# First layer of a four-layer graph network: order of mask and leaky step, row products in column strips, order of TensorE's work

### Which function is being tuned?

```python
h = jnp.maximum(_layernorm(x, axis=-1), 0.0)
x = x + _L0_gnn_ref(h, L0_gnn_W, L0_gnn_a, L0_gnn_beta, adj)
...
def _L0_gnn_ref(x, W, a, beta, mask):
    h = jnp.einsum('bnc,cf->bnf', x, W)
    a1, a2 = (a[:F_, 0], a[F_:, 0])
    s1 = jnp.einsum('bnf,f->bn', h, a1)
    s2 = jnp.einsum('bnf,f->bn', h, a2)
    e = jax.nn.leaky_relu(s1[:, :, None] + s2[:, None, :], negative_slope=ALPHA)
    e = e * mask[None, :, :]
    att = jax.nn.softmax(e, axis=2)
    h_prime = jnp.einsum('bij,bjf->bif', att, h)
    return jax.nn.elu(h_prime + beta * h)
```

### What was edited?

- The mask is multiplied in as the scores leave PSUM; the leaky step is then one VectorE operation, max(0.2 e, e), in place in SBUF. ScalarE's copy times 0.2 is gone.
- `wa` is padded with zeros to 32 columns for each chunk; the two row products go to partitions 0 to 31 and 32 to 63 of pS and are not accumulated. `rows_a` and `rows_b` have 64 rows, with a column of `pick` as scale and the other as bias, and the score product sums over 64 partitions.
- TensorE turns the probabilities graph by graph as each is ready, ahead of the tokens of g+2, and runs the attention of g ahead of the scores and the projection of g+1.
- ScalarE copies probT between the two row copies, and splits the norm and the copies of hw into halves. VectorE takes the maximum ahead of the step `elu` and `combine` ahead of `residual`.

```diff
@@ -28,6 +28,7 @@
+STRIP = 32
@@ -188,7 +189,7 @@
-        leak, e, prob = sb("leak", [128, GB, N]), sb("e", [128, GB, N]), sb("prob", [128, GB, N])
+        e, prob = sb("e", [128, GB, N]), sb("prob", [128, GB, N])
@@ -196,7 +197,7 @@
         u_raw = {k: sb(f"raw_{k}", [128, C, D]) for k in ('u3', 'u5')}
         gated = [(u_raw['u3'], c.u3), (u_raw['u5'], c.u5), (w_raw['w5'], c.w5), (w_raw['w4'], c.w4),
                  (w_raw['w3'], c.w3)]
-        rows_a, rows_b = sb("rows_a", [2, TOK]), sb("rows_b", [2, TOK])
+        rows_a, rows_b = sb("rows_a", [2 * STRIP, TOK]), sb("rows_b", [2 * STRIP, TOK])
         top, total, rtotal = sb("top", [128, GB]), sb("total", [128, GB]), sb("rtotal", [128, GB])
         b_raw = {k: sb(f"raw_{k}", [128, C]) for k in ('w3_b', 'w4_b', 'w5_b', 'u3_b', 'u5_b', 'bq')}
         sb("lead_wide", [128, 56])
...
         def turn_probs(pe, g):
-            pe.wait_ge(prob_ready, g * GB + GB)
             need(pe, probT_ready, g)
             for b in range(GB):
+                pe.wait_ge(prob_ready, g * GB + b + 1)
                 last = pe.transpose(pP[:, b * N:b * N + N], prob[:, b, :], c.ident[:])
             last.then_inc(pt_ready, 1)
 
@@ -353,9 +354,10 @@
             def token_rows(g, p):
 
                 pe.wait_ge(hT_ready, g * C + C)
-                need(pe, lrelu_ready, g)
+                need(pe, e_ready, g)
                 for k in range(C):
-                    last = pe.matmul(pS[0:2, :], c.wa[:, :, k], hT[p][:, k, :], start=(k == 0), stop=(k == C - 1))
+                    last = pe.matmul(pS[k * STRIP:k * STRIP + STRIP, :], c.wa[:, k, :], hT[p][:, k, :],
+                                     start=True, stop=True)
                 last.then_inc(rows_ready, 1)
 
             def scores(g):
@@ -405,22 +407,22 @@
             def body(g, p):
                 if exists(g + 1):
                     token_rows(g + 1, 1 - p)
-                if exists(g + 2):
-                    turn_tokens(g + 2, p)
                 if isinstance(g, int) and g == 0:
                     pe.wait_ge(gated_lo, len(gated))
                 turn_probs(pe, g)
+                if exists(g + 2):
+                    turn_tokens(g + 2, p)
+                attend(pe, g, p)
                 if exists(g + 1):
                     scores(g + 1)
                     project(g + 1, 1 - p)
-                attend(pe, g, p)
 
             pe.wait_ge(ident_ready, 1)
             warm_up(14)
             turn_adjacency()
             warm_up(40)
             turn_tokens(0, 0)
-            pe.wait_ge(wa_ready, 1)
+            pe.wait_ge(wa_ready, 2)
             token_rows(0, 0)
             scores(0)
             project(0, 0)
@@ -429,10 +431,10 @@
             over_groups(pe, body, end=G - 1)
 
         def scalar_program(act):
-            def norm(g, p):
+            def norm(g, p, graphs=range(GB)):
                 act.wait_ge(norm_in.factors_ready, g + 1)
                 need(act, t_ready, (g - 1) * C)
-                for b in range(GB):
+                for b in graphs:
                     i = g * GB + b
                     act.activation(xn[p][:, b, :], c.x[:, bass.ds(i, 1), :].rearrange("p a d -> p (a d)"), ACT.Relu,
                                    bias=c.nmr[:, bass.ds(i, 1)], scale=c.rstd[:, bass.ds(i, 1)]).then_inc(normed, 1)
@@ -443,22 +445,18 @@
                     act.wait_ge(t_ready, g * C + k + 1)
                     act.activation(hT[p][:, k, :], pT[k][:], ACT.Copy).then_inc(hT_ready, 1)
 
-            def take_rows(g):
+            def take_rows(g, which=(0, 1)):
                 act.wait_ge(rows_ready, g + 1)
                 need(act, s_ready, g)
-                for rows, one, other in ((rows_a, 0, 1), (rows_b, 1, 0)):
-                    act.activation(rows[:], pS[0:2, :], ACT.Identity, scale=c.ident[0:2, one:one + 1],
-                                   bias=c.ident[0:2, other:other + 1]).then_inc(rows_taken, 1)
-
-            def take_scores(g):
-                act.wait_ge(s_ready, g + 1)
-                need(act, lrelu_ready, g)
-                act.mul(leak[:].rearrange("p a b -> p (a b)"), pS[:], 0.2).then_inc(leak_ready, 1)
-
-            def take_hw(g, p):
+                for one in which:
+                    other = 1 - one
+                    act.activation((rows_a, rows_b)[one][:], pS[0:2 * STRIP, :], ACT.Identity, scale=c.pick[:, one:one + 1],
+                                   bias=c.pick[:, other:other + 1]).then_inc(rows_taken, 1)
+
+            def take_hw(g, p, halves=(0, 1)):
                 need(act, o_ready, (g - 1) * 2)
                 need(act, bhw_ready, g - 1)
-                for k in range(2):
+                for k in halves:
                     act.wait_ge(w_ready, g * 2 + k + 1)
                     act.activation(hw[p][:, 2 * k:2 * k + 2, :].rearrange("p a b -> p (a b)"), pW[k][:], ACT.Copy
                                    ).then_inc(hw_ready, 1)
@@ -477,32 +475,38 @@
                     act.activation(gated[n][1][0][:].rearrange("p c d -> p (c d)"), turned[n][:], ACT.Copy
                                    ).then_inc(gated_hi, 1)
 
-            def next_norm(g):
+            def next_norm(g, graphs):
 
                 act.wait_ge(t_ready, (G - 1 + g) * C)
                 act.wait_ge(norm_out.factors_ready, g + 1)
-                for b in range(GB):
+                for b in graphs:
                     i = g * GB + b
                     act.activation(gth.h[g][:, b, :], c.x[:, i, :], ACT.Relu, bias=c.nmr[:, i:i + 1],
                                    scale=c.rstd[:, i:i + 1]).then_inc(gth.h_ready, 1)
 
             def body(g, p):
                 if exists(g + 1):
-                    take_rows(g + 1)
+                    take_rows(g + 1, (0,))
+                take_probT(act, g)
+                if exists(g + 1):
+                    take_rows(g + 1, (1,))
                 if exists(g + 2):
                     take_hT(g + 2, p)
-                if exists(g + 1):
-                    take_scores(g + 1)
                 if not isinstance(g, int) or g > 0:
                     elu_exp(act, g - 1)
-                take_probT(act, g)
                 if exists(g + 3):
-                    norm(g + 3, 1 - p)
+                    norm(g + 3, 1 - p, (0, 1))
                 elif g + 3 - G < 2:
-                    next_norm(g + 3 - G)
+                    next_norm(g + 3 - G, (0, 1))
                 if exists(g + 1):
-                    take_hw(g + 1, 1 - p)
+                    take_hw(g + 1, 1 - p, (0,))
+                if exists(g + 3):
+                    norm(g + 3, 1 - p, (2, 3))
+                elif g + 3 - G < 2:
+                    next_norm(g + 3 - G, (2, 3))
+                if exists(g + 1):
                     probs(g + 1)
+                    take_hw(g + 1, 1 - p, (1,))
                 if isinstance(g, int) and g == 1:
                     act.wait_ge(w1_landed, 16)
                     act.activation(c.W1[0][:], w1_raw[:], ACT.Copy).then_inc(w1_hi, 1)
@@ -514,11 +518,11 @@
                                        ).then_inc(bv_wide_ready, 1)
 
             act.wait_ge(transposed, 1)
+            act.wait_ge(picked, 1)
             act.activation(c.adjT[:], pP[:, 0:N], ACT.Copy).then_inc(adjT_ready, 1)
             norm(0, 0)
             take_hT(0, 0)
             take_rows(0)
-            take_scores(0)
             norm(1, 1)
             probs(0)
             take_hT(1, 1)
@@ -558,10 +562,14 @@
             pool.memset(c.eps[:], EPS).then_inc(cleared, 1)
             pool.memset(c.power[:], -0.5).then_inc(cleared, 1)
             pool.memset(c.minus[:], -1.0).then_inc(cleared, 1)
+            pool.memset(c.wa[:], 0.0).then_inc(cleared, 1)
             pool.wait_ge(cleared, 1)
             pool.affine_select(out=c.ident[:], in_=c.ident[:], compare_op=ALU.not_equal, fill=1.0,
                                base=0, pattern=[[-1, N]], channel_multiplier=1).then_inc(ident_ready, 1)
-            pool.wait_ge(cleared, 4)
+            pool.wait_ge(ident_ready, 1)
+            pool.tensor_tensor(c.pick[:], c.ident[0:2 * STRIP, 0:2], c.ident[0:2 * STRIP, STRIP:STRIP + 2], ALU.add
+                               ).then_inc(picked, 1)
+            pool.wait_ge(cleared, 5)
             for g in range(AHEAD):
                 norm_factors(pool, c, norm_in, g)
             pool.wait_ge(w_landed, 3 * 16)
@@ -570,17 +578,19 @@
 
         def vector_program(dve):
             def leaky_scores(g):
-                dve.wait_ge(leak_ready, g + 1)
+                dve.wait_ge(e_ready, g + 1)
+                dve.scalar_tensor_tensor(flat(e[:]), flat(e[:]), 0.2, flat(e[:]), ALU.mult, ALU.max
+                                         ).then_inc(lrelu_ready, 1)
+
+            def mask_scores(g):
+                dve.wait_ge(s_ready, g + 1)
                 need(dve, prob_ready, g * GB)
 
-                dve.tensor_tensor(flat(e[:]), pS[:], flat(leak[:]), ALU.max).then_inc(lrelu_ready, 1)
-
-            def mask_scores(g):
```

(33 more changed lines are left out.)

### What did one profiled run look like?

One profiled execution on the slowest core, in us unless ns is written; L12 is line 12 of the kernel. 1 busy time (PEld: TensorE's weight loads), 2 busy tenths in 40 slices (PEclk: granted clock), 3 DMA queues, 4 the chain that ended last, 5 costly groups with the idle time before them and its releaser, 6 DMA issues.

```text
span 1430.7 us, 28053 instructions
## 1 busy us (share of the span) xinstructions
PE 1396.0 (98%) x9653; PEld 1188.6 (83%) x9653; DVE 1076.3 (75%) x2017; ACT 974.3 (68%) x1826; POOL 481.4 (34%) x495
## 2 busy tenths in 40 slices
PE   7999999999999999999999999999998999999998
PEld 6666689888888888888888888888887888888887
DVE  5888879667766766776667667667669898898896
ACT  6878975655566656566656566656557888888886
POOL 2668777501100101110010111001014656665654
PEclk9999999999999999999999999999999999999999
DMA  9100000000000000000000000000000000000001
GB/s 323 33 0 0 0 2 0 1 0 1 1 1 0 0 0 0 0 0 0 0 0 0 0 0 0 0 0 1 0 1 8 23 29 22 22 22 29 22 22 38
DMA packets 23087, 21.65 MB, mean 15 GB/s; under 512 B 3328, under 2 KB 22144, under 8 KB 23040
## 3 DMA queue, kind: packets, MB, share of 16 engines
q1 hardware_dynamic: 23040, 21.05, 4.5%
HBM read 12.66 MB, written 8.39 MB: 15 GB/s over the span
## 4 chain that ended last, share of the span: by engine, by line
PE 66%; issue 14%; POOL 13%; DVE 4%; ACT 2%; POOLq 0%; DVEq 0%; ACTq 0%
PE l_pH L995 18%; PE l_pR L995 18%; PE l_pZ L995 9%; POOL l_logit L1617 7%; PE l_pT L1037 6%; PE l_pT L1005 3%; PE l_pZ L788 3%; POOL x_stream L1636 2%; PE l_pW L375 1%; POOL l_low L542 1%; PE l_pT L1020 1%; DVE l_u L296 1%; PE y L771 1%; POOL rstd L160 1%; PE l_pY L771 1%
## 5 line engine op out<-in xcount | busy, mean ns | idle before, releaser
L1217 DVE TENSOR_TENSOR l_aT_lo<-l_pT,l_aT_hi 128x512 fp32r<-128x512 f32 x94 | 63.6, 690 | 120.9 <-ACT l_aT_hi L1124 120.9
L1617 POOL TENSOR_TENSOR l_logit<-l_logit,l_top 128x512 f32<-128x512 f32 x124 | 127.7, 1040 | 58.3 <-DVE l_top L1670 51.9
L157 POOL TENSOR_TENSOR l_ve<-l_mv,eps 128x4 f32<-128x4 f32 x16 | 12.6, 790 | 386.7 <-DVE l_mv L149 386.7
L157 POOL TENSOR_TENSOR l_in_ve<-l_in_mv,eps 128x4 f32<-128x4 f32 x48 | 14.4, 299 | 335.5 <-DVE l_in_mv L149 335.5
L1665 DVE TENSOR_TENSOR l_logit<-l_pS,mask 128x512 f32<-128x512 f32 x128 | 84.7, 682 | 41.8 <-PE l_pS L1404 41.7
L1132 ACT ACTIVATE l_hv<-l_pH,bh 128x512 f32<-128x512 f32 x96 | 66.2, 689 | 68.0 <-PE l_pH L995 68.0
L1138 ACT ACTIVATE l_hT_hi<-l_hT 128x512 fp32r<-128x512 f32 x64 | 39.5, 633 | 103.3 <-DVE l_hT L1233 103.3
L1551 ACT ACTIVATE l_prob<-l_logit 128x512 f32<-128x512 f32 x128 | 80.6, 630 | 31.2 <-POOL l_logit L1617 28.8
L1225 DVE TENSOR_TENSOR l_d<-l_hv,l_hT 128x1024 f32<-128x1024 f32 x48 | 59.0, 1230 | 47.6 <-ACT l_hv L1132 47.1
L1124 ACT ACTIVATE l_aT_hi<-l_pT 128x512 fp32r<-128x512 f32 x94 | 54.2, 592 | 59.6 <-PE l_pT L1037 59.6
L1037 PEld LDWEIGHTS l_pT<-adjT,l_nat 128*128 128x128 f32 x752 | 90.0, 191 | 5.4 <-issue 2.9
(11 more groups left out here) (253 smaller groups left out, 4627.0 us busy)
## 6 DMA issues: line engine op xcount, KB each, us to landing
x_stream<-in_x SPq DMA_DIRECT2D x16, 512.0 KB, 8.8
out<-x_stream SPq DMA_DIRECT2D x32, 256.0 KB, 2.2
l_raw_w<-in_L_gnn_w_w SPq DMA_DIRECT2D x3, 512.0 KB, 6.4
l_raw_u<-in_L_gnn_u_w SPq DMA_DIRECT2D x2, 256.0 KB, 7.4
l_u<-in_L_gnn_a SPq DMA_DIRECT2D x1, 256.0 KB, 4.6
W<-in_L_gnn_W SPq DMA_DIRECT2D x1, 256.0 KB, 5.1
l_L_gnn_weight<-in_L_gnn_weight SPq DMA_DIRECT2D x1, 256.0 KB, 9.0
l_L_gnn_Wq<-in_L_gnn_Wq SPq DMA_DIRECT2D x1, 256.0 KB, 6.2
```

Of the source, the lines that this page charges most:

```text
L1217: dve.tensor_tensor(aT[1][:, k, :], pT[k][:], aT[0][:, k, :].bitcast(F32), ALU.subtract).then_inc(a_lo_ready, 1)
L1617: pool.tensor_tensor(logit[:, r], logit[:, r], bcast(top[:, r], N), ALU.subtract).then_inc(shifted, 1)
```

### How fast was the old version?

| what | value |
|---|---|
| time, median of 3 | 1432.02 us (1431.62 to 1432.37) |
| profiled execution, its own time | 1432.53 us |
| its span in the trace | 1430.7 us |
| busy, TensorE matmul | 1396.0 us (98%) |
| busy, VectorE | 1076.3 us (75%) |
| busy, ScalarE | 974.3 us (68%) |
| busy, GpSimd | 481.4 us (34%) |

### What happened to the run time?

New time over old: 1.0021, so close to no change.

The changed kernel takes 1434.72 us (median of 12 executions, 1433.70 to 1436.93), the kernel before 1431.62 us beside it. The ratio is 1.0021, with a 95% interval from 1.0014 to 1.0029: 3.1 us slower, where 9 us faster was forecast. The profiled execution took 1435.14 us; its span is 1433.3 us and its mean granted clock 0.996.

A forecast was written before the change was run, and what follows sets the result against it. TensorE and VectorE, each busy about 9.3 us a group, were taken as the bound, with 10.0 us expected. Saving 0.6 us in 14 groups (8 us) plus 1 us at the ends takes 1432 to 1423 us; 8 in 10 between 1413 and 1433.

The forecast's parts named there:

- TensorE then needs about 9.3 us: First layer, each group: overlapping row matmuls take 0.9 us off TensorE's 10.2 us busy time, leaving about 9.3 us.
- 0.6 us a group of the 0.9 us saved: First layer: TensorE saves 0.9 us, but groups only fall from 10.6 to 10.0 us, giving 8 us over 14 groups.
- shorten waits or lengthen them: First layer: the other moves, including the new orders, change waits either way; no size was given.
- VectorE keeps three operations of the same size, so its 9.3 us stay: First layer, each group: VectorE's busy time was expected to stay at 9.3 us, the same bound as TensorE's.
- A loop now running scores, mask, maximum, exponentials, transposes, attention and back to scores: First layer: this loop and two equally bound engines keep groups from reaching 9.3 us; 10.0 us was taken.
- The forecast's other side: First layer: waits for probabilities and their copy cost 1.3 us a group, exceeding 0.9 gained: 1438 us; slower given 0.13.
- About 1 us more at the layer's ends: Start and end of the first layer: a further gain of about 1 us beside the groups' 8 us.

### Why was the prediction wrong?

**The main cause.** Two reorderings cost more than the rest of the change gains: the attention put ahead of the next group's scores on TensorE, and VectorE's new order (mask, leaky step and maximum in a row, then `elu` and `combine` ahead of the residual). With both taken back, and transposes that no one reads put where TensorE waits, to hold its clock, the kernel takes 1427.12 us, 4.7 less than before (ratio 0.9966, 0.9952 to 0.9979). VectorE's new order put on top of that gives 1432.21 us, a loss of 5.1. The attention ahead of the scores, with the filler transposes gone, gives the changed kernel, 1434.72 us, a loss of 2.5 more. In six groups at a granted clock of 1.00 the same steps are 10.23, 10.61 and 10.80 us a group, 10.40 in the kernel before. The shares hold for this way of adding them: VectorE's old order alone, with the attention still ahead of the scores, made the changed kernel slower, 1438.24 us. The two orders depend on one another.

**"TensorE then needs about 9.3 us": the step that failed.** The forecast took the busiest engine's busy time for the bound and made 0.6 us a group of the 0.9 us saved; of the orders it said that they "shorten waits or lengthen them", and gave them nothing in the sum. The row product did fall from 1.88 to 1.05 us. But with only the row products in strips, the kernel before took 1432.40 us against 1431.79 (1.0006, 0.9993 to 1.0019), and with both chunks accumulated again the changed kernel took 1434.78 against 1434.72. At the same clock the strips gain 1 to 2 us of the 12, and at most 0.13 us a group in the six groups. TensorE was busy 96% of the time, and still not the bound: with the strips alone its waits for probabilities and row copies grew from 5.8 to 13.3 us in a stretch of 120 us, nearly by what the row products had saved. In place of a gain of 0.6 us, a group became 0.4 us longer in the six groups, by the orders that the sum left out.

**"VectorE keeps three operations of the same size, so its 9.3 us stay".** Right for the operations, wrong for their order. In a group in which VectorE waits for nobody, combine to combine went from 10.25 to 10.90 us: steps that need each other now follow directly (0.72 us from start to start in place of 0.61, and 0.25 idle behind `elu`). GpSimd's `low`, the input of the exponential in the exponential linear step, now meets the residual and takes 3.54 us in place of 2.77. `elu` takes 2.48 in place of 1.22 where it meets GpSimd's `bhw` (beta times hw); before, the residual paid that instead, so this moved rather than grew.

**"A loop now running scores, mask, maximum, exponentials, transposes, attention and back to scores".** Seen, but not priced. The way from the first exponential to the end of the scores grew from 4.2 to 6.6 us, against 0.6 us saved by the copy times 0.2 that is gone. Some 1.5 us of it is the attention's place and 0.9 us ScalarE's new order: with the attention behind the scores again the way took 5.1 us. The forecast's other side, that waits for the probabilities and their copy cost more than the row product gains and the time is 1438 us, was right in kind and is 3.3 us from the measured time. The forecast's 1423 us is 11.7 us away. That it came closer is in part luck, since it priced neither VectorE's order nor the clock.

**"About 1 us more at the layer's ends".** The changed kernel was ahead by 1.25 us at the row product of group 2 (36.61 against 37.86 us) and behind by 0.84 at the last attention (189.84 against 189.00): what came in at the start went in the groups. In these two traces the kernel before also lost time to a low clock inside the layer (0.90 from 60 to 90 us, a projection of 6.57 us in place of 3.65), which hides part of its lead, and the changed kernel lost some behind it (0.98 from 190 to 300 us, 1.00 in the kernel before).

**What stays open.** How the 5.1 us of VectorE's order divide among the late `low`, the gaps and the place of `elu` was read from the traces and not tried one by one. Nor was it tried how the gain of 4.7 us divides among strips, fused step, ScalarE's order, the earlier transposes of the probabilities, which stayed as changed too, and the filler. At the same clock that gain is 3.3 us, and the strips alone gave about 1.6, so no gain of the rest is shown by itself. The kernel before was not run with strips and filler together.

### What carries over to other kernels?

An engine that is 96% busy is the bound only if work taken from it shortens the time; take the suspected work away alone before building on it, and compare at the same granted clock. In a loop over several engines, price the order of each one: put what others wait for first (here the scores), and put independent work between steps that need each other. When a fix leaves TensorE idle, look at its granted clock before calling the fix useless.

### What did the runs show of the hardware?

- TensorE's granted clock answered to waits of about 1 us a group. With the attention behind the scores the same kernel took 1430.64 us at a mean granted clock of 0.999 and 1440.21 at 0.992; the profiled execution, at 0.999, shows 11.7 us of such waits from 60 to 180 us. With transposes that no one reads in that place the clock was 0.996 to 0.998 and the scatter 1.8 us. The kernel before, with only its row products made shorter by 0.83 us a group, had 0.986 to 0.996 in place of 0.994 to 0.998.
- On VectorE, a 128x512 float32 operation started 0.72 us behind the one that it needs, and 0.61 us behind one that it does not need.
- Two float32 products of 512 columns in two column strips took 1.05 us, in one strip one after the other 1.88: 1.79 times as fast. The Trainium skill, "TensorE: Matmul & The Clock Gate", section "Why this matters for your kernels", gives 2.38 times for three strips of 32 columns; the trace agrees that strips run side by side, and no run here times three.
